# Attention loop by group, key block and head, with the four products of a key block back to back in four column quarters

## The chip, the cores and the metric

The kernel runs on one core of a Trainium2 chip. A core has a matrix engine (TensorE, PE in the profile, with its weight loads shown as PEld), a vector engine (DVE), a scalar engine (ACT), a general engine (POOL), and a queue that issues transfers (SP). The metric is the device time in microseconds (us) of one execution; lower is better.

## The reference

A two-layer language-model tower over 16 sequences of 512 tokens, width 192. Layer 0 is a state-space block and a top-1 expert block; layer 1 is the attention block that the change touches, and a gated expert block. The part that matters:

```python
qkv = x @ W_qkv + b_qkv                                   # 12 heads of 16
q, k, v = (qkv[:, :, i].transpose(0, 2, 1, 3) for i in range(3))
scores = jnp.einsum('bhqd,bhkd->bhqk', q, k) / np.sqrt(D)
attn = jax.nn.softmax(scores, axis=-1)
out = jnp.einsum('bhqk,bhkd->bhqd', attn, v)
return out.reshape(B, S, E) @ W_out + b_out
```

## The kernel before

The program has three phases, one after another: the state-space block of all sequences (a loop over 16 sequences of 64 steps each), the sorted experts of layer 0, and layer 1. Layer 1 is a loop of 16 rounds, one sequence (`b`) each, and in a round the attention comes first and the experts after it. The engines have their own instruction lists, each executed in the written order, and signal each other with counting semaphores. Nothing reorders the work: the order of the loops in the source is the order on each engine.

In a round, the attention of 12 heads (`HEADS`), in 3 groups (`HG`) of 4 heads (`HPG`), goes through these steps:

- `scores` (line 1724 on PE): a product of queries and keys of one head and one block of 128 queries (`TC` = 4 blocks), into one of two banks of psY. DVE takes the negative maximum of each row (`maximum`, L1330) and frees the bank. Heads 3 to 7 are done ahead of the loop, heads 8 to 11 inside its first four turns.
- After the last head of a group DVE splits the maxima into three bf16 parts (`split_maxima`), PE transposes them (`transpose_maxima`, L1750, written to partitions 0 to 11), ACT copies them (`copy_maxima`, L993), and SP carries them through DRAM into three more rows of the queries (L602 writes, L604 reads).
- The loop proper: `scores_less_maximum` (L1758) makes scores less the maximum, keys on partitions and 512 queries on columns, into one of three banks of psW; ACT takes the exponential into a quarter of the tile pT (L1002), of which there are two; `weighted_values` (L1766) multiplies it with the values. The product's output has 32 partitions (16 values, a column of ones that gives the row sum, and zeros), and goes to quarter `32 * (hd % 4)` of bank psB or psC (by group). Over the four key blocks of a head the product accumulates there.
- After a group DVE copies psB or psC into `og` (L1377).

Operands of `scores` and `scores_less_maximum` are bf16; those of `weighted_values` are fp32, and the profile shows two matmul records (two passes) for each such product. So of 48 products of a round there are 96 records.

Within the loop the next sequence's work is also started: DVE adds the layer-0 experts' result (`add_experts`), normalises it (`moments`, `normalise`, with one POOL instruction, L655), PE transposes it after turn 6 (`front_transposes`, L1477), ACT copies that after turn 7 (`copy_transposed`, L813), PE projects the queries in turn 9 (`project`, L1705), and DVE splits those (`split_first`, `split_rest`) ahead of the `og` copy of group 1.

Of the kernel before, what the change touches and what calls it, by code (L numbers as in the profile page):

```python
# [12 lines left out]
ACT = mybir.ActivationFunctionType  # L13
# [5 lines left out]
TC = T // P  # L19
# [13 lines left out]
HEADS, HD = 12, 16  # L33
HPG, HG = 4, 3
# [24 lines left out]
MAXIMA_AFTER = {0: 1, 4: 2}  # L59
# [12 lines left out]
def tower(nc, tok, emb, pos, in_w, conv_w, conv_b, xproj_w, xproj_dt, a_log, dt_bias, d_skip, out_w,  # L72
# [3 lines left out]
    with ctx:  # L76
# [728 lines left out]
        def _(act):  # L805
# [182 lines left out]
            with act.Fori(0, NB) as b:  # L988
                def copy_maxima(g):
                    act.wait_ge(nm_tr.sem, nm_tr.at(b, g + 1))  # L990
                    if g >= 1:
                        act.wait_ge(nm_out.sem, nm_out.at(b, 16 * g))
                    act.activation(nm_T[:], psY[0:3 * HPG, 2, 0:T // 2].bitcast(BF16), ACT.Copy).then_inc(nm_c.sem, 1)  # L993

                copy_maxima(0)
                for hd in range(HEADS):
                    for c in range(TC):
                        q = hd * TC + c
                        act.wait_ge(s2.sem, s2.at(b, q + 1))
                        if hd >= 2 and c == 0:  # L1000
                            act.wait_ge(pv.sem, pv.at(b, hd - 1))
                        act.activation(pT[hd % 2][:, c, :], psW[:, q % 3, :], ACT.Exp).then_inc(pexp.sem, 1)  # L1002
                    if hd in MAXIMA_AFTER:
                        copy_maxima(MAXIMA_AFTER[hd])
                    if hd == 7:
                        copy_transposed(n3, b + 1, 0, xqT, front_banks)
                copy_transposed(n4, b, 0)
                copy_transposed(n4, b, 1)
                act.wait_ge(gate_mm.sem, gate_mm.at(b, 1))
                act.activation(gate_s[:], psY[:, 0, 0:TC * E].rearrange("p (c e) -> p c e", c=TC), ACT.Tanh,  # L1010
                               scale=0.5).then_inc(gate_tanh.sem, 1)
                for e in range(E + 1):
                    act.wait_ge(fp.sem, fp.at(b, e + 1))
                    if e >= 3:
                        act.wait_ge(fsilu.sem, fsilu.at(b, e - 2))
                    act.activation(th[:, e % 3, :], psW[:, e % 2, :], ACT.Tanh, scale=0.5).then_inc(ftanh.sem, 1)  # L1016
# [451 lines left out]
        def _(pe):  # L1468
# [271 lines left out]
            with pe.Fori(0, NB) as b:  # L1740

                def transpose_maxima(g):
                    split_up = in_register(pe, nm_step.at(b, 5 * (g + 1)))
                    pe.wait_ge(pool_set.sem, POOL_SETS)
                    if g >= 1:
                        pe.wait_ge(nm_c.sem, in_register(pe, nm_c.at(b, g)))
                    pe.wait_ge(nm_step.sem, split_up)
                    nm_ps = psY[0:3 * HPG, 2, 0:T // 2].bitcast(BF16)
                    for c in range(TC):
                        mm = pe.transpose(nm_ps[:, c * P:(c + 1) * P], nm_p[:, c, g, :, :].rearrange("p r h -> p (r h)"), identb[:])  # L1750
                    mm.then_inc(nm_tr.sem, 1)

                def scores_less_maximum(hd, c):

                    q = hd * TC + c
                    if q >= 3:
                        pe.wait_ge(pexp.sem, pexp.at(b, q - 2))
                    pe.matmul(psW[:, q % 3, :], ks[0:99, hd, c * P:(c + 1) * P], qs[0:99, hd, :],  # L1758
                              start=True, stop=True).then_inc(s2.sem, 1)

                def weighted_values(hd, kc):
                    g, r = hd // HPG, 32 * (hd % HPG)
                    pe.wait_ge(pexp.sem, pexp.at(b, TC * hd + kc + 1))
                    if hd == 8 and kc == 0:
                        pe.wait_ge(og_c.sem, og_c.at(b, 1))
                    mm = pe.matmul((psB, psC)[g % 2][r:r + 32, :], vA[:, kc, hd, :], pT[hd % 2][:, kc, :],  # L1766
                                   start=(kc == 0), stop=(kc == TC - 1))
                    if kc == TC - 1:
                        mm.then_inc(pv.sem, 1)


                for hd in range(EARLY_HEADS, 2 * HPG):
                    for c in range(TC):
                        scores(b, hd, c)
                    if hd == HPG:
                        transpose_maxima(0)
                pe.wait_ge(v_ready.sem, v_ready.at(b, TC))
                for hd in range(HEADS):
                    if hd % HPG == 0:
                        pe.wait_ge(nm_sent.sem, nm_sent.at(b, 16 * (hd // HPG + 1)))  # L1780
                    for c in range(TC):
                        scores_less_maximum(hd, c)
                        if hd < HPG:
                            scores(b, hd + 2 * HPG, c)
                        if hd >= 1:
                            weighted_values(hd - 1, c)

                        if hd == 9:
                            project(b + 1, 0, c)
                    if hd in MAXIMA_AFTER:  # L1790
                        transpose_maxima(MAXIMA_AFTER[hd])
                    if hd == 6:
                        front_transposes(b + 1)
                for kc in range(TC):
                    weighted_values(HEADS - 1, kc)
                pe.wait_ge(og_c.sem, og_c.at(b, HG))
                pe.wait_ge(qk_step.sem, qk_step.at(b + 1, 2))
                o_bank = (psY[:, 0], psY[:, 1], psY[:, 2], psC[:])
                for c in range(TC):
                    for g in range(HG):  # L1800
                        mm = pe.transpose(o_bank[c][:, g * P:(g + 1) * P], og[:, g, c * P:(c + 1) * P], ident[:])
                    mm.then_inc(og_tr.sem, 1)
                pe.wait_ge(a_norm.sem, a_norm.at(b, 2 * TC))
                transposes(n4, xn)
                pe.wait_ge(n4.T.sem, n4.T.at(b, KT))
                for c in range(TC):
                    for k in range(KT):
                        mm = pe.matmul(psY[:, c // 2, (c % 2) * D:(c % 2 + 1) * D], xnT[:, k, c * P:(c + 1) * P],
                                       wo_sb[:, k, :], start=(k == 0), stop=(k == KT - 1))
                    if c % 2:  # L1810
                        mm.then_inc(ao.sem, 1)

                for step in range(KT * KT):
                    project(b + 1, 1, step)
                project_values()
                pe.wait_ge(n4.xn.sem, n4.xn.at(b, TC))
                transposes(n4, xn)
                pe.wait_ge(n4.T.sem, n4.T.at(b, 2 * KT))
                logits(gate_w_sb, gate_mm.sem, psY[:, 0, :])

                def expert_out2(e):
                    pe.wait_ge(fhid.sem, fhid.at(b, e + 1))
                    if e >= 1:
                        pe.wait_ge(facc.sem, facc.at(b, TC * e))
                    for c in range(TC):
                        mm = pe.matmul(psY[:, 1 + c // 2, (c % 2) * D:(c % 2 + 1) * D],  # L1826
                                       hid[e % 2][:, c * P:(c + 1) * P], f2_sb[:, e, :], start=True, stop=True)
                    mm.then_inc(fout.sem, 1)

                pe.wait_ge(v_ready.sem, v_ready.at(b + 1, TC))  # L1830
                pe.wait_ge(gate_tanh.sem, gate_tanh.at(b, 1))
                for e in range(E + 1):
                    if e >= 2:
                        pe.wait_ge(fhid.sem, fhid.at(b, e - 1))
                    h2 = psW[:, 2, :] if e % 2 == 0 else psY[:, 0, :]
                    for w, dst in ((f1_sb, psW[:, e % 2, :]), (f3_sb, h2)):
                        for k in range(KT):
                            mm = pe.matmul(dst, w[:, k, e, :], xnT[:, k, :], start=(k == 0), stop=(k == KT - 1))  # L1838
                    mm.then_inc(fp.sem, 1)
                    if e == EARLY_EXPERT:  # L1840
                        laid_out(b + 1)
                    for hd, c in early_tiles(e):
                        scores(b + 1, hd, c)
                    if e >= 1:
                        expert_out2(e - 1)
                expert_out2(E)
# [37 lines left out]
```

## Time and profile before

| | us |
|---|---|
| median of 3 runs | 8759.74 |
| lowest, highest | 8747.69, 8762.98 |
| profiled execution, device time | 8757.83 |
| its span, first to last instruction | 8755.9 |

Busy shares over the span: PE 78%, DVE 79%, ACT 43%, POOL 47%. They are means over three phases of different kinds: the state-space phase takes about the first 60% of the span, and layer 1 about the last 31%. For a change inside the attention loop only rows of that loop tell anything. Times in the rows count from the first instruction; the loop of the first round begins at 6055.28 us.

### The profile page before, as it was taken

What the parts mean: (1) busy time and instruction counts of PE and PEld (TensorE: products, weight loads), DVE (VectorE), ACT (ScalarE), POOL (GpSimd) and SP (SyncE); (2) the same over time, 40 slices, a digit from 0 to 9 for tenths busy, and PEclk for the clock granted to TensorE, in tenths of its full rate; (3) what the DMA queues carried; (4) which work ended last, traced back from release to release, by engine and by line L of the source; (5) the groups of instructions that cost most, each with busy time, mean ns of one, the idle gap of its engine ahead of it and who ended that gap; (6) DMA issues with size and microseconds to landing.
All of it is one profiled execution on the core that took longest, in us unless ns stands there. A gap on an engine that the chain in (4) does not pass through costs nothing.

```text
span 8755.9 us, 73805 instructions
## 1 busy us (share of the span) xinstructions
PE 6849.9 (78%) x17282; PEld 2792.9 (32%) x17283; DVE 6877.0 (79%) x7290; ACT 3746.2 (43%) x6177; POOL 4092.5 (47%) x1618
## 2 busy tenths in 40 slices
PE   5777777777777777777777777597889888888988
PEld 2232233223223323223223222362333332333333
DVE  5999999999999999999999999223554555455455
ACT  3555555555555555555555555132112222222221
POOL 5777777777677677777777776120000000000000
PEclk8999888989998989989988989798888888988988
DMA  2232333233333323233232332311211121121111
GB/s 79 105 106 104 106 104 106 104 104 106 105 104 105 106 105 105 103 105 106 103 105 105 106 104 90 85 37 34 36 24 26 28 33 28 25 36 25 25 32 30
DMA packets 289225, 675.19 MB, mean 77 GB/s; under 512 B 30163, under 2 KB 148947, under 8 KB 288867
## 3 DMA queue, kind: packets, MB, share of 16 engines
q1 hardware_dynamic: 279075, 652.03, 24.7%
q0 software_dynamic: 9792, 20.10, 0.7%
q14 instruction: 342, 2.80, 0.1%
q8 instruction: 16, 0.26, 0.0%
HBM read 619.26 MB, written 52.76 MB: 77 GB/s over the span
## 4 chain that ended last, share of the span: by engine, by line
issue 60%; DVE 27%; PE 8%; POOL 3%; DMA 1%; SPq 1%; DVEq 1%; ACT 0%; POOLq 0%; ACTq 0%
DVE state L1165 12%; DVE state L1162 7%; DVE state L1172 5%; PE psW L1657 2%; POOL drive L742 1%; PE psY L1602 1%; PE psY L1667 1%; PE psC L1657 1%; POOL dt_next L700 1%; DMA rows_bc<-bc_dram 1%; PE psY L1596 1%; POOL u L751 1%; DVE xc L1091 0%; DVE gz L1099 0%; PE psB L1568 0%
## 5 line engine op out<-in xcount | busy, mean ns | idle before, releaser
L1602 PE MATMUL psY<-state,ident 128*128 128x512 f32 x6144 | 3360.9, 691 | 1364.6 <-DVE state L1172 1363.6
L742 POOL TENSOR_TENSOR drive<-u,rows_bc 128x1536 f32<-128x1536 f32 x1024 | 3522.5, 3441 | 1353.9 <-DVE state L1165 1347.2
L1162 DVE TENSOR_TENSOR_SCAN state<-psW,drive 128x1024 f32<-128x1024 f32 x1024 | 2337.8, 2283 | 102.1 <-POOL drive L742 78.9
L1602 PEld LDWEIGHTS psY<-state,ident 128*128 128x128 f32 x6144 | 1239.1, 214 | 3354.8 <-DVE state L1172 2092.9
L905 ACT ACTIVATE psW<-dt,a_neg 128x511 f32<-128x511 f32 x2048 | 1330.4, 682 | 1403.9 <-DVE state L1162 1398.9
L1172 DVE TENSOR_TENSOR state<-state,psC 128x1536 f32<-128x1536 f32 x1024 | 1771.0, 1730 | 0.8 <-ACT psC L917 0.8
L655 POOL TENSOR_TENSOR rstd<-vare,neg_half 128x4 f32<-128x4 f32 x33 | 33.3, 1008 | 2685.4 <-DVE vare L1057 2685.4
L1165 DVE TENSOR_TENSOR_SCAN state<-psW,drive 128x512 f32<-128x512 f32 x1024 | 1227.1, 1198 | 0.0
L917 ACT ACTIVATE psC<-rows_bc 128x512 f32<-128x512 f32 x1024 | 615.8, 601 | 906.7 <-DVE state L1172 906.7
L1002 ACT ACTIVATE pT<-psW 128x512 f32<-128x512 f32 x768 | 458.0, 596 | 738.0 <-PE psW L1758 738.0
L909 ACT ACTIVATE psW<-dt,a_neg 128x511 f32<-128x511 f32 x1024 | 686.4, 670 | 0.0
L1330 DVE TENSOR_REDUCE neg_max<-psY 128x1 f32<-128x512 f32 x576 | 383.6, 689 | 257.5 <-PE psY L1724 196.6
L1766 PE MATMUL psB<-pT,vA 128*32 128x512 f32 x1024 | 524.7, 619 | 0.0
L1838 PE MATMUL psW<-xnT,f_sb 96*128 96x512 f32 x896 | 454.8, 652 | 33.6 <-DVE vA L1325 33.6
L1724 PE MATMUL psY<-ks,qs 96*128 96x512 bf16 x576 | 304.0, 541 | 139.3 <-DVE neg_max L1330 139.3
L1016 ACT ACTIVATE th<-psW 128x512 f32<-128x512 f32 x144 | 86.0, 597 | 757.7 <-PE psW L1838 499.8
L1301 DVE TENSOR_SCALAR qk_f<-psY,bqk_sb 96x512 f32<-96x512 f32 x34 | 25.4, 747 | 446.8 <-PE psY L1705 446.8
L1255 DVE SCALAR_TENSOR_TENSOR xt_sl<-xt_th,psW 128x512 f32<-128x512 f32 x72 | 49.6, 688 | 351.5 <-ACT xt_th L956 351.5
L1758 PE MATMUL psW<-qs,ks 99*128 99x512 bf16 x768 | 319.9, 417 | 0.0
L1451 DVE SCALAR_TENSOR_TENSOR sl<-th,psW 128x512 f32<-128x512 f32 x144 | 99.1, 688 | 221.0 <-ACT th L1016 220.8
L1766 PE MATMUL psC<-pT,vA 128*32 128x512 f32 x512 | 267.6, 605 | 0.0
L1444 DVE SCALAR_TENSOR_TENSOR h<-psY,cw,h 128x192 f32<-128x192 f32 x576 | 199.7, 409 | 83.0 <-PE psY L1826 83.0
(264 smaller groups left out, 5973.6 us busy)
## 6 DMA issues: line engine op xcount, KB each, us to landing
rows_bc<-bc_dram SPq DMA_DIRECT2D x1024, 512.0 KB, 3.6
parts_dram<-parts SPq DMA_DIRECT2D x34, 576.0 KB, 3.7
qs<-parts_dram SPq DMA_DIRECT2D x102, 192.0 KB, 6.0
ks<-parts_dram SPq DMA_DIRECT2D x102, 192.0 KB, 12.2
xt_in<-x_sorted SPq DMA_DIRECT2D x72, 96.5 KB, 1.9
h_in<-h_dram SPq DMA_DIRECT2D x17, 384.0 KB, 3.5
y_in<-y_tok SPq DMA_DIRECT2D x17, 384.0 KB, 4.1
h_dram<-h SPq DMA_DIRECT2D x16, 384.0 KB, 4.6
```

The source lines that it names most:

```text
L742: pool.tensor_tensor(drive[n % 2][:], u[:], rows_bc[n % ROWS_AHEAD][:, 0, :].unsqueeze(1).to_broadcast([P, M3, T]), ALU.mult).then_inc(dri ...
L905: last = act.activation(psW[:, m, 1:T], dt[:, m, 1:T], ACT.Exp, scale=a_neg[:, m, n:n + 1])
L909: act.activation(psW[:, 2, 1:T], dt[:, 2, 1:T], ACT.Exp, scale=a_neg[:, 2, n:n + 1]).then_inc(decayed_b.sem, 1)
L917: act.activation(psC[:], rows_bc[i][:, 1, :], ACT.Copy).then_inc(c_copied.sem, 1)
L1002: act.activation(pT[hd % 2][:, c, :], psW[:, q % 3, :], ACT.Exp).then_inc(pexp.sem, 1)
L1162: dve.tensor_tensor_scan(flat(state[n % RING])[:, 0:2 * T], psW[:, 0:2, :].rearrange("p m t -> p (m t)"), flat(drive[n % 2])[:, 0:2 * T], ...
L1165: dve.tensor_tensor_scan(state[n % RING][:, 2, :], psW[:, 2, :], drive[n % 2][:, 2, :], 0.0, ALU.mult, ALU.add).then_inc(scanned_b.sem, 1)
L1172: dve.tensor_tensor(state[n % RING][:], state[n % RING][:], psC[:].unsqueeze(1).to_broadcast([P, M3, T]), ALU.mult).then_inc(weighed_s.sem, 1)
L1330: dve.tensor_reduce(neg_max[:, c, hd:hd + 1], scores_bank(hd, c), AX.X, ALU.max, negate=True).then_inc(mx.sem, 1)
L1602: mm = pe.matmul(psY[:, m, :], ident[:], state[n % RING][:, m, :], start=False, stop=(n == NS - 1), skip_group_check=True)
L1766: mm = pe.matmul((psB, psC)[g % 2][r:r + 32, :], vA[:, kc, hd, :], pT[hd % 2][:, kc, :], start=(kc == 0), stop=(kc == TC - 1))
L1838: mm = pe.matmul(dst, w[:, k, e, :], xnT[:, k, :], start=(k == 0), stop=(k == KT - 1))
```

## The change

The loop over heads and key blocks becomes a loop over turns. Before, turn `hd` covered the four key blocks of one head, and after each `scores_less_maximum` of that head came one product of the head before it. Now turn `4 * group + key block` covers the four heads of one group at one key block: first the four `scores_less_maximum` (and, in the first four turns, the four `scores`; in turn 9, the four steps of `project`), then the four products of the turn before, of four heads, one right after the other. Each of the four writes its own quarter of 32 partitions. They wait once, for all four exponentials, and signal once. A turn is 4 exponentials and 4 products as before, the counts of all semaphores stay, and what hangs on the turn number (transposes of maxima after turns 0 and 4, front transposes after 6, copies after 7, projection in 9) keeps its number.

```diff
@@ scalar engine
-                for hd in range(HEADS):
-                    for c in range(TC):
-                        q = hd * TC + c
+                for turn in range(HG * TC):
+                    for r in range(HPG):
+                        q = turn * HPG + r
                         act.wait_ge(s2.sem, s2.at(b, q + 1))
-                        if hd >= 2 and c == 0:
-                            act.wait_ge(pv.sem, pv.at(b, hd - 1))
-                        act.activation(pT[hd % 2][:, c, :], psW[:, q % 3, :], ACT.Exp).then_inc(pexp.sem, 1)
+                        if turn >= 2 and r == 0:
+                            act.wait_ge(pv.sem, pv.at(b, turn - 1))
+                        act.activation(pT[turn % 2][:, r, :], psW[:, q % 3, :], ACT.Exp).then_inc(pexp.sem, 1)
@@ matrix engine
-                def weighted_values(hd, kc):
-                    g, r = hd // HPG, 32 * (hd % HPG)
-                    pe.wait_ge(pexp.sem, pexp.at(b, TC * hd + kc + 1))
-                    if hd == 8 and kc == 0:
+                def weighted_values(turn):
+                    g, kc = turn // TC, turn % TC
+                    pe.wait_ge(pexp.sem, pexp.at(b, HPG * (turn + 1)))
+                    if turn == 2 * TC:
                         pe.wait_ge(og_c.sem, og_c.at(b, 1))
-                    mm = pe.matmul((psB, psC)[g % 2][r:r + 32, :], vA[:, kc, hd, :], pT[hd % 2][:, kc, :],
-                                   start=(kc == 0), stop=(kc == TC - 1))
-                    if kc == TC - 1:
-                        mm.then_inc(pv.sem, 1)
+                    for r in range(HPG):
+                        mm = pe.matmul((psB, psC)[g % 2][32 * r:32 * r + 32, :], vA[:, kc, HPG * g + r, :], pT[turn % 2][:, r, :],
+                                       start=(kc == 0), stop=(kc == TC - 1))
+                    mm.then_inc(pv.sem, 1)
...
-                    for c in range(TC):
-                        scores_less_maximum(hd, c)
-                        if hd < HPG:
-                            scores(b, hd + 2 * HPG, c)
-                        if hd >= 1:
-                            weighted_values(hd - 1, c)
-                        if hd == 9:
-                            project(b + 1, 0, c)
+                    for r in range(HPG):
+                        scores_less_maximum(turn, r)
+                        if turn < TC:
+                            scores(b, turn + 2 * HPG, r)
+                        if turn == 9:
+                            project(b + 1, 0, r)
+                    if turn >= 1:
+                        weighted_values(turn - 1)
...
-                for kc in range(TC):
-                    weighted_values(HEADS - 1, kc)
+                weighted_values(HG * TC - 1)
```

## Rows read from the trace of the kernel before

**Rows 1.** The page's first line.
```profile
span 8755.9 us, 73805 instructions
```
**Rows 2.** Loop of first and last round: length, busy of PE, PEld, DVE, ACT, POOL, clock.
```profile
6055.28:6128.36 73.08, 72.73 (x185) 14.12 (x183) 25.83 (x57) 30.46 (x52) 1.01 (x1) 0.95 0.07 20
8600.50:8674.10 73.60, 73.24 (x185) 14.17 (x183) 25.84 (x58) 30.46 (x52) 1.01 (x1) 0.94 0.07 19
```
**Rows 3.** Timeline, one step of turn 11: start, length, engine, line, operands, idle before.
```profile
6121.78 0.39 PE L1758 MATMUL psW<-qs,ks 99*128 99x512 bf16 x1
6122.10 1.05 PE L1766 MATMUL psB<-pT,vA 128*32 128x512 f32 x2
6122.21 0.60 ACT L1002 ACTIVATE pT<-psW 128x512 f32<-128x512 f32 x1 [0.62 <-PE psW L1758]
6123.08 0.39 PE L1758 MATMUL psW<-qs,ks 99*128 99x512 bf16 x1
```
**Rows 4.** Timeline, the last five products of the first and of the last round.
```profile
6124.70 0.14 PEld L1766 LDWEIGHTS psB<-pT,vA 128*32 128x32 f32 x4 [0.23 <-issue]
6124.70 3.63 PE L1766 MATMUL psB<-pT,vA 128*32 128x512 f32 x10
...
8670.43 3.63 PE L1766 MATMUL psB<-pT,vA 128*32 128x512 f32 x10
```
**Rows 5.** Timeline, transposes of maxima after turn 4, beside a product of head 3.
```profile
6083.75 0.62 PE L1766 MATMUL psB<-pT,vA 128*32 128x512 f32 x1
6083.76 0.39 PE L1750 MATMUL psY<-identb,nm_p 128*12 128x128 bf16 x4
```
**Rows 6.** Timeline, one step of turn 1 to 3, with a score and its maximum.
```profile
6064.38 0.39 PE L1758 MATMUL psW<-qs,ks 99*128 99x512 bf16 x1
6064.61 0.38 PE L1724 MATMUL psY<-ks,qs 96*128 96x512 bf16 x1
...
6065.03 0.69 DVE L1330 TENSOR_REDUCE neg_max<-psY 128x1 f32<-128x512 f32 x1 [0.82 <-PE psY L1724]
6065.90 0.39 PE L1758 MATMUL psW<-qs,ks 99*128 99x512 bf16 x1
```
**Rows 7.** Timeline, the beginning of turn 1, at the lower clock.
```profile
6059.85 0.61 PE L1758 MATMUL psW<-qs,ks 99*128 99x512 bf16 x1
...
6060.81 1.92 PE L1766 MATMUL psB<-pT,vA 128*32 128x512 f32 x2
```
**Rows 8.** Timeline of DVE, from the last maximum to the next sequence's normalised rows.
```profile
6078.67 0.69 DVE L1330 TENSOR_REDUCE neg_max<-psY 128x1 f32<-128x512 f32 x1 [0.82 <-PE psY L1724]
...
6085.49 1.25 DVE L1062 TENSOR_SCALAR xn<-h_in,mv,rstd 128x192 f32<-128x192 f32 x4 [1.12 <-POOL rstd L655]
```
**Rows 9.** Timeline of the SP queue, the two transfers of group 2's maxima.
```profile
6085.59 0.33 SPq L602 DMA_DIRECT2D nm_dram<-nm_T  x1
6086.96 0.27 SPq L604 DMA_DIRECT2D qs<-nm_dram  x1
```
**Rows 10.** Timeline, front transposes (round 1) and their two copies on ACT (round 4).
```profile
6095.11 1.08 PE L1477 MATMUL psY<-ident,xn 128*96 128x128 f32 x8
...
6610.24 1.07 ACT L813 ACTIVATE xqT<-psY 96x512 f32<-96x512 f32 x2
```
**Rows 11.** Timeline, one step of the projection in turn 9.
```profile
6107.70 1.10 PE L1705 MATMUL psY<-xqT,wq_sb 96*96 96x512 f32 x2
6108.64 0.38 PE L1758 MATMUL psW<-qs,ks 99*128 99x512 bf16 x1
```
**Rows 12.** Timeline of DVE, from the projection's second half to the copy of group 1.
```profile
6115.51 0.75 DVE L1301 TENSOR_SCALAR qk_f<-psY,bqk_sb 96x512 f32<-96x512 f32 x1 [3.70 <-PE psY L1705]
...
6120.85 0.68 DVE L1377 COPY og<-psC 128x512 f32<-128x512 f32 x1
```
**Rows 13.** Two stretches, ahead of and behind the loop; columns as in rows 2.
```profile
6040.00:6054.00 14.00, 10.27 (x21) 1.99 (x21) 12.18 (x23) 0.59 (x1) 0.00 (x0) 0.50 0.01 2
6128.40:6148.40 20.00, 14.33 (x84) 11.37 (x84) 13.45 (x36) 2.35 (x5) 1.01 (x1) 1.00 0.01 2
```

More of the change, by code:

```diff
@@ L995, in _ @@
                 copy_maxima(0)
-                for hd in range(HEADS):
-                    for c in range(TC):
-                        q = hd * TC + c
+                for turn in range(HG * TC):
+                    for r in range(HPG):
+                        q = turn * HPG + r
                         act.wait_ge(s2.sem, s2.at(b, q + 1))
-                        if hd >= 2 and c == 0:
-                            act.wait_ge(pv.sem, pv.at(b, hd - 1))
-                        act.activation(pT[hd % 2][:, c, :], psW[:, q % 3, :], ACT.Exp).then_inc(pexp.sem, 1)
-                    if hd in MAXIMA_AFTER:
-                        copy_maxima(MAXIMA_AFTER[hd])
-                    if hd == 7:
+                        if turn >= 2 and r == 0:
+                            act.wait_ge(pv.sem, pv.at(b, turn - 1))
+                        act.activation(pT[turn % 2][:, r, :], psW[:, q % 3, :], ACT.Exp).then_inc(pexp.sem, 1)
+                    if turn in MAXIMA_AFTER:
+                        copy_maxima(MAXIMA_AFTER[turn])
+                    if turn == 7:
                         copy_transposed(n3, b + 1, 0, xqT, front_banks)
@@ L1751, in transpose_maxima, with scores_less_maximum @@
                     mm.then_inc(nm_tr.sem, 1)
-                def scores_less_maximum(hd, c):
-                    q = hd * TC + c
+                def scores_less_maximum(turn, r):
+                    q, hd, c = turn * HPG + r, HPG * (turn // TC) + r, turn % TC
                     if q >= 3:
@@ L1777, in _ @@
                 pe.wait_ge(v_ready.sem, v_ready.at(b, TC))
-                for hd in range(HEADS):
-                    if hd % HPG == 0:
-                        pe.wait_ge(nm_sent.sem, nm_sent.at(b, 16 * (hd // HPG + 1)))
-                    for c in range(TC):
-                        scores_less_maximum(hd, c)
-                        if hd < HPG:
-                            scores(b, hd + 2 * HPG, c)
-                        if hd >= 1:
-                            weighted_values(hd - 1, c)
-                        if hd == 9:
-                            project(b + 1, 0, c)
-                    if hd in MAXIMA_AFTER:
-                        transpose_maxima(MAXIMA_AFTER[hd])
-                    if hd == 6:
+                for turn in range(HG * TC):
+                    if turn % TC == 0:
+                        pe.wait_ge(nm_sent.sem, nm_sent.at(b, 16 * (turn // TC + 1)))
+                    for r in range(HPG):
[6 more added lines that the diff above has]
+                        weighted_values(turn - 1)
+                    if turn in MAXIMA_AFTER:
+                        transpose_maxima(MAXIMA_AFTER[turn])
+                    if turn == 6:
                         front_transposes(b + 1)
-                for kc in range(TC):
-                    weighted_values(HEADS - 1, kc)
+                weighted_values(HG * TC - 1)
                 pe.wait_ge(og_c.sem, og_c.at(b, HG))
```

## The prediction

> **What bounds the kernel now.** The page's span comes first, 8755.9 us [rows 1]; the profiled execution's own time is 8757.83 us, 2 us more, and the median of the runs is 8759.74, another 2 us. I sum against 8757.8. The change lies wholly in the attention loop of layer 1, so the next view is the table of stretches over that loop, from its first score to the copy of the last group: 73.08 us in the first round and 73.60 in the last [rows 2], with 16 rounds some 1174 us, 13% of the span. In it PE is busy in all but 0.4 us, ACT for 30.46 us and DVE for 25.83. So PE's own list sets the length of the loop. Nothing else can be hiding it, and time taken off PE there is worth its full amount until ACT or DVE or a hand-over takes its place.
>
> The timeline of one step shows what PE does: a score (L1758) starts at 6121.78, its product (L1766) at 6122.10, the next score at 6123.08 [rows 3]. A step takes 1.30 us, 0.32 for the score and 0.98 for the product's two passes, and a turn of four steps 5.20. ACT's exponential takes 0.60 of each 1.30 and then waits. The product fills only 32 of 128 columns of the array, and its neighbours are always full-width scores, so nothing can run beside it.
>
> There is one place in the trace where two products of different heads stand back to back: the end of the loop, where the last product of head 10 (quarter 2) is followed by the four of head 11 (quarter 3). The merged row has 10 passes in 3.63 us [rows 4]. Were each pass to follow the one before it, 0.62 us for the last and nine equal slots before it would give slots of 0.33 us. But in one quarter, accumulating, a step of a pair is 1.05 - 0.62 = 0.43 [rows 3, 5]. At 0.43, 3.63 us is 7 x 0.43 + 0.62: eight passes long, not ten. Two passes of head 10 ran beside two of head 11. The weight loads say the same: the first four, two of each head, all lie within 0.14 us [rows 4]. The last round ends with the same row [rows 4]. A second place agrees: transposes that write 12 partitions of quarter 0 start 0.01 us after a pass of head 3 in quarter 3, and are done within it [rows 5].
>
> **The change, part by part.** Work per round is the same: 48 scores, 48 exponentials, 48 products, 16 early scores. What moves is the order, and with it which work can overlap.
>
> *Products.* If four quarters overlap as two do, a block of four products costs what one costs now, 0.98, and I add 0.02 for three further starts of under 0.01 each [rows 5]: 1.00 us, where four cost 3.92. Bounds: no less than 0.98, and no more than all eight passes in line (below).
>
> *Turns 4 to 8, 10 and 11.* The four scores stand in a row, and there are three banks of psW, so the fourth waits for the exponential of the first. That is a new wait with no work in front of it, and the products are queued behind it on PE: score to exponential 0.43 (6121.78 to 6122.21), exponential 0.60 [rows 3], some 0.05 for the signal back (0.43 less the score's 0.39 is 0.04), then score to product 0.32 and the block 1.00. Sum 2.40 us for 5.20. ACT needs 4 x 0.60 = 2.40 for the same turn: it is now as late as PE, which is the floor of this stage.
>
> *Turns 2 and 3.* Four early scores are interleaved with DVE's maxima on two banks. Score to maximum is 0.42, a maximum 0.69 [rows 6]. In a turn the first early score starts at 0.23, its maximum runs 0.65 to 1.34, the second 1.34 to 2.03, so the fourth score starts at 2.08 with the second's bank; 0.32 later, at 2.40, the products, at 3.40 the turn ends, and DVE finishes the fourth maximum by 3.42. Before, four steps of 1.52 (6064.38 to 6065.90) made 6.08 [rows 6].
>
> *Turn 0 and turn 1.* Turn 0 has no products and stays: turn 1 starts 4.57 us into the loop [rows 2, 7]. Turn 1 begins at the low clock: two scores take 0.96 and a product 1.92 [rows 7]. Four pairs 3.8; the block lies between 1.00 and 1.92, and I take 1.4, since the clock rises about then: 5.2.
>
> *What stands at fixed turns.* After turn 4, four transposes: 0.39 us [rows 5], no longer under a product of another quarter, so charged. After turn 6, front transposes: 1.08 [rows 10]. They wait for DVE's chain from the last maximum, 7.38 us (6079.36 to 6086.74) [rows 8]. After turn 7 ACT's two copies, 1.07 [rows 10], push ACT back and so turn 8. Turn 9: a step of projection is 0.94 from its start to the next score [rows 11], and 4 x (0.32 + 0.94) + 1.00 = 6.04.
>
> The new clock of the loop, in us from its start: turn 1 at 4.57, turn 2 at 9.8, 3 at 13.2, 4 at 16.6, 5 at 19.4 (with 0.39), 6 at 21.8, 7 at 25.3 (with 1.08), 8 at 27.7, 9 at 31.2 (with 1.07), 10 at 37.2, 11 at 39.6. In turn 11 the four exponentials follow one another from 0.43 to 2.83; products at 2.88, done after 1.05, copied at 3.96 or so. Loop end 43.5 us for 73.1: 29.6 us less.
>
> *What is late next.* Three hand-overs must still fit. (a) Last maximum at 16.6, plus 7.38 is 24.0; the front transposes want it at 24.2: it just fits, and a late one costs PE as much as it is late, with everything behind it. (b) Group 2's maxima: transposes at about 19.0, the first transfer 1.83 later (6083.76 to 6085.59), the second 1.37 after that [rows 5, 9], so issued at 22.2; turn 8 wants it landed at 27.7. 5.5 us are left for the landing, which no row shows alone; the first transfer landed and was followed within 1.37. The SP queue has nothing else in that stretch but the two fetches, issued as early as before. (c) DVE's split of the queries, from the projection's second half to the copy of group 1 done, takes 6.02 [rows 12]; started 1.1 after the last step of projection (35.3) it ends at 42.4, ahead of the last copy at 43.4.
>
> *Sum.* 16 x 29.6 = 474 us; 8757.8 - 474 = 8284. Bounds of this case alone: with 2.7 us less per round (transposes hidden, copies hidden, turn 1 at the high clock) 8241; with 2 us more for late hand-overs 8316. I forecast 8280 us.
>
> **The rivals.**
>
> *Two at a time.* Rows 4 show two quarters overlapping, not four. If only two stream together, a block is two pairs: 0.86 longer, 12 blocks, 10.3 us a round, 165 in all: about 8450. For it: four fp32 streams out of memory at once are nowhere in the trace. Against: two run with no loss at all.
>
> *Passes in written order.* If a pass may not start ahead of one written before it, head A's second pass holds back head B's first, and a block is five slots of 0.43, not two: 3 x 0.43 = 1.29 more, 12 x 16 times, 248 us: about 8530. Against: the end of the loop would then have nine slots and last 0.43 longer than its 3.63 [rows 4].
> The Trainium skill ("TensorE: Matmul & The Clock Gate", The mechanism) states that matmuls start and end in strict program order; with two-pass products that would be this rival, and the trace does not agree: 3.63 us is eight passes.
>
> *The low clock.* The loop now runs at 0.94 to 0.95 of the full clock, the loss at its beginning, where turn 1 still runs at the low level [rows 2, 7]. New are waits of some 0.3 us in each turn. Of two stretches with PE alike busy, 10.27 of 14 us and 14.33 of 20, one was at 0.50 (1.2 GHz) and one at 1.00 (2.4 GHz) [rows 13]: the first lies among the maxima ahead of the loop, the second came straight from the full loop. I take it that a loop at 2.4 GHz stays there; if it fell to 1.2 GHz after turn 3, a turn costs 0.64 + 0.60 + 0.05 + 0.48 + 1.92 = 3.69, 1.3 more in seven turns, and 5.6 more in turn 9: 14.7 us a round, 235 in all: 8515; for half of it about 8400.
>
> *The products stay in line, loads hidden.* The change would then not do what it is written for: a block is 7 x 0.43 + 0.55 = 3.56, 2.56 more than in the forecast, 12 times 30.7 us, and the gain of 29.6 is gone: 8760 to 8780. For it only that four are more than two.
>
> *Slower.* If a weight load in another quarter had to wait for the running pass to end, each pass would cost its whole 0.62 and a load of up to 0.14 [rows 4, 5]: a block of eight is 6.1 us, 5.1 more than 1.00, 12 x 16 times about 980 us against the 474: some 9260. It becomes slower as soon as a block takes over 1.00 + 29.6 / 12 = 3.5 us. Against: at the loop's end four loads lie within 0.14 us, two of them for the other quarter while a pass streams.
> The Trainium skill states in the same section that a weight load overlaps a running matmul only when the row group differs; the four products share all rows, so by it this rival would hold. The trace does not agree, by those loads of 0.14 us.
>
> **How the numbers follow.** Overlap of four at the full clock 0.70 (8280); two at a time 0.08 (8450); written order 0.04 (8530); low clock 0.09 (8400 to 8515); in line 0.05 (8770); slower 0.04 (9260). The range runs from 8215, below the best sum of the forecast's own case, to 8450, which takes in two at a time and the milder half of the low clock; what is left out is 0.04 + 0.05 + 0.05 + 0.04, under 0.2. A measurement of this kernel can tell about 0.2%, 17 us, from no change. Faster by more: the first four cases and a little of the fifth, 0.92; within: most of the fifth, 0.04; slower: the last, 0.04.
>
> **What would show it.** In the changed trace, the eight passes of a turn merge to one row of about 1.1 us, with eight loads near its start, and the next score 1.00 after it. A turn from 4 on takes 2.40, its exponentials nearly end to end; turns 2 and 3 take 3.4, with maxima nearly end to end; the loop takes 43 to 44 us in every round, and the rest of a round stays. I am wrong in size if the block is 1.9 (two at a time) or 2.3 (written order); if the loop's clock is well under 0.9; if the front transposes or turn 8's first score show an idle time ended by DVE or a transfer; and wrong in kind if the block is over 3.5.

## The result and the profile after

The changed kernel takes 8248.66 us (median of 4 runs, 8244.91 to 8264.26), the kernel before 8760.21 beside it; the ratio is 0.9424, with a 95% interval of 0.9409 to 0.9439. The medians lie 512 us apart and by themselves give 0.9416, inside that interval. In two later sets beside other kernels it took 8256.5 and 8256.8, ratios 0.9422 [0.9408, 0.9435] and 0.9424 [0.9411, 0.9437]. The forecast was 8280, the range 8215 to 8450.

The head of the page after. The span is 493 us shorter than in [rows 1].

```profile
span 8262.5 us, 73789 instructions
PE 6296.3 (76%) x17282; PEld 2729.0 (33%) x17283; DVE 6868.0 (83%) x7290; ACT 3699.7 (45%) x6177; POOL 4092.3 (50%) x1618
```

The same two stretches as in [rows 2], from the first score of the loop to the copy of the last group, in the first and the last round: window, length, then busy time of PE, PEld, DVE, ACT and POOL, granted clock, DMA share, GB/s.

```profile
6055.22:6096.92 41.70, 38.00 (x185) 10.17 (x183) 25.30 (x58) 27.61 (x52) 1.01 (x1) 0.90 0.09 27
8135.90:8178.20 42.30, 38.69 (x185) 10.17 (x183) 25.30 (x57) 27.61 (x52) 1.01 (x1) 0.88 0.08 25
```

The loop takes 41.70 us where it took 73.08, and 42.30 where it took 73.60: 31.3 us less, which would be 501 in 16 rounds. Counted over all 16 loops it is 499; the stretches behind them are 5 us longer in this execution (more on these below), and the span lost 493. The same 185 matmul records and 183 loads are in it. PE is no longer busy all the time; it waits some 3.6 us in a loop. The clock's mean is lower mostly because the slow beginning is now a larger part of the loop; it also lasts a little longer, 8.5 to 10.1 us where it ended after 6.3 to 9.5.

A turn from the second half of the loop (timeline: start, length, engine, line, operands, idle before; the product is line 1768 in this kernel). It answers to [rows 3].

```profile
6080.35 2.06 ACT L1002 ACTIVATE pT<-psW 128x512 f32<-128x512 f32 x4 [1.31 <-PE psW L1758]
6081.01 0.39 PE L1758 MATMUL psW<-qs,ks 99*128 99x512 bf16 x1 [0.34 <-ACT pT L1002]
6081.33 0.16 PEld L1768 LDWEIGHTS psC<-pT,vA 128*32 128x32 f32 x8 [0.23 <-issue]
6081.33 1.07 PE L1768 MATMUL psC<-pT,vA 128*32 128x512 f32 x8
...
6082.33 0.82 PE L1758 MATMUL psW<-qs,ks 99*128 99x512 bf16 x3
```

Eight passes of four products last 1.07 us, no longer than the two of one product did (1.05), all eight weight loads lie within 0.16 us, and the next turn's scores start 1.00 us after the block. The fourth score stands alone: it waited 0.34 us for an exponential. That is the wait that the change brings.

A turn with early scores, for [rows 6]: DVE's four maxima are one row now, with 0.82 us of idle time before them, where each had 0.82 of its own.

```profile
6067.87 0.39 PE L1758 MATMUL psW<-qs,ks 99*128 99x512 bf16 x1
6068.51 2.49 DVE L1330 TENSOR_REDUCE neg_max<-psY 128x1 f32<-128x512 f32 x4 [0.82 <-PE psY L1724]
6070.18 1.06 PE L1768 MATMUL psB<-pT,vA 128*32 128x512 f32 x8
6071.18 0.82 PE L1758 MATMUL psW<-qs,ks 99*128 99x512 bf16 x3
```

And the hand-over that the prediction called the next to be late, for [rows 8, 10]: DVE's rows are done at 6077.12 + 1.25 = 6078.37, PE comes to the front transposes at 6078.94.

```profile
6077.12 1.25 DVE L1062 TENSOR_SCALAR xn<-h_in,mv,rstd 128x192 f32<-128x192 f32 x4 [1.12 <-POOL rstd L655]
6078.94 1.08 PE L1477 MATMUL psY<-ident,xn 128*96 128x128 f32 x8
```

### The profile page after: what moved, and what is told of

The parts are those of the page before. It is cut to its first block, busy times and chain, and to the rows that moved or that the text cites. A ratio compares the mean times of both kernels' runs of the same rounds, so it can differ in the third digit from the quotient of the medians.

```text
span 8262.5 us, 73789 instructions
## 1 busy us (share of the span) xinstructions
PE 6296.3 (76%) x17282; PEld 2729.0 (33%) x17283; DVE 6868.0 (83%) x7290; ACT 3699.7 (45%) x6177; POOL 4092.3 (50%) x1618
## 4 chain that ended last, share of the span: by engine, by line
issue 57%; DVE 28%; PE 8%; POOL 3%; DMA 1%; SPq 1%; DVEq 1%; ACT 0%; POOLq 0%; ACTq 0%
DVE state L1165 13%; DVE state L1162 8%; DVE state L1172 5%; PE psW L1657 2%; POOL drive L742 1%; PE psY L1602 1%; PE psY L1667 1%; PE psC L1657 1%; POOL dt_next L700 1%; DMA rows_bc<-bc_dram 1%; PE psY L1596 1%; POOL u L751 1%; DVE xc L1091 0%; DVE gz L1099 0%; PE psB L1680 0%
## 5 line engine op out<-in xcount | busy, mean ns | idle before, releaser
L1002 ACT ACTIVATE pT<-psW 128x512 f32<-128x512 f32 x768 | 413.0, 601 | 316.8 <-PE psW L1758 316.8
L1758 PE MATMUL psW<-qs,ks 99*128 99x512 bf16 x768 | 289.8, 425 | 46.9 <-ACT pT L1002 46.9
L1837 PEld LDWEIGHTS psW<-xnT,f_sb 96*128 96x128 f32 x896 | 188.7, 216 | 225.8 <-issue 187.4
L1825 PE MATMUL psY<-f_sb,hid 128*128 128x192 f32 x1152 | 231.5, 348 | 27.2 <-DVE h L1444 27.2
L1825 PEld LDWEIGHTS psY<-f_sb,hid 128*128 128x128 f32 x1152 | 211.7, 204 | 63.5 <-DVE h L1444 31.9
```

Source lines behind the costliest of these rows:

```text
L1002: act.activation(pT[turn % 2][:, r, :], psW[:, q % 3, :], ACT.Exp).then_inc(pexp.sem, 1)
```

## The experiments

**One quarter for all four.** Is it the quarters, or the new order with fewer switches between wide scores and narrow products? Everything of the change stays but the place of the outputs: the four products of a turn all write the quarter of their key block, so four heads are summed.

```diff
-mm = pe.matmul((psB, psC)[g % 2][32 * r:32 * r + 32, :], ..., start=(kc == 0), stop=(kc == TC - 1))
+mm = pe.matmul((psB, psC)[g % 2][32 * kc:32 * kc + 32, :], ..., start=(r == 0), stop=(r == HPG - 1))
```

> The changed kernel's order in all things, but the four products of a turn write one and the same quarter (that of the key block), so heads are summed together and the output is not the reference's; counts, sizes and waits stay. Theory (the gain is the overlap of four column quarters): the eight passes of a block run in line, 8 x 0.43 + 0.12 = 3.56 us for 1.00, so 2.56 more in 12 blocks and 16 rounds, 491 us: about 8740 us, nearly all of the gain lost. Rival (the gain is the new order, fewer switches between wide scores and narrow products): stays at about 8250.

Measured: 8711.82 us, ratio to before 0.9946 [0.9929, 0.9963]. Timeline of a block:

```profile
6077.59 3.62 PE L1768 MATMUL psB<-pT,vA 128*32 128x512 f32 x8
6081.15 0.82 PE L1758 MATMUL psW<-qs,ks 99*128 99x512 bf16 x3
```

The block is 3.62 us for 1.07, and the next score 3.56 after its start, as priced. Of the 0.0576 of the ratio that the change gains, 0.0054 is left: that part is the order's, the rest needs the quarters.

**The order by heads, with like beside like.** The kernel before, with its heads and quarters, only that the four scores of a turn stand ahead of the four products of the head before. Those four accumulate in one quarter.

```diff
-                        if hd >= 1:
-                            weighted_values(hd - 1, c)
                         if hd == 9:
                             project(b + 1, 0, c)
+                    if hd >= 1:
+                        for kc in range(TC):
+                            weighted_values(hd - 1, kc)
```

> The kernel before with its order by heads and its quarters, but with the four scores of a turn ahead of the four products of the head before. Those four accumulate in one quarter. Theory (only quarters overlap): a block of eight passes in line, 3.6 us, a turn of about 5.0 for 5.2: 8710 to 8740, as with one quarter. Rival (grouping like with like brings the gain): 8250 to 8500.

Measured: 8710.37 us, ratio 0.9946 [0.9930, 0.9961], with the same block:

```profile
6086.71 3.62 PE L1766 MATMUL psC<-pT,vA 128*32 128x512 f32 x8
```

Two different orders of heads with all products of a block in one quarter give the same time. Standing back to back is worth 0.5% by itself.

**The new order without neighbours.** The four quarters, but each product behind a score, waiting for its own exponential alone.

```diff
...
+                        if turn >= 1:
+                            weighted_values(turn - 1, r)
                         if turn == 9:
                             project(b + 1, 0, r)
-                    if turn >= 1:
-                        weighted_values(turn - 1)
...
```

> The changed kernel's order of heads and its four quarters, but each product stands behind a score again, as before the change. Theory (products overlap only when nothing full-width stands between them): a step is 1.30 us again, a turn 5.20, the whole about 8760 us, ratio to before 0.998 to 1.002. Rival (a product in another quarter can run on beside the score that follows it): a step falls toward the exponential's pace, the whole between 8300 and 8500.

Measured: 8741.58 us, ratio 0.9982 [0.9972, 0.9992]. The step is what it was, 1.30 us between products; the last row is the end of the loop, which answers to [rows 4].

```profile
6085.25 1.04 PE L1767 MATMUL psC<-pT,vA 128*32 128x512 f32 x2
6086.23 0.39 PE L1758 MATMUL psW<-qs,ks 99*128 99x512 bf16 x1
6086.55 1.04 PE L1767 MATMUL psC<-pT,vA 128*32 128x512 f32 x2
...
6121.00 1.90 PE L1767 MATMUL psB<-pT,vA 128*32 128x512 f32 x10
```

Quarters alone do nothing while a full-width score stands between them. The small gain that is there has its place in the one spot where products still touch: the ten passes at the loop's end take 1.90 us where they took 3.63, 1.73 less. Four of the ten are for quarter 3, and 1.90 is four slots of 0.43 and the end of the last pass. In the profiled execution the 16 loops are 27 us shorter, close to 16 times 1.73; the medians show 17, as executions of this kernel range from 8729 to 8752. It is the change in miniature.

**Two quarters, A, B, A, B and A, A, B, B.** How far does the overlap go, and does the order inside a block count? Two quarters for the four products, pairs of heads summed.

```diff
+o = 32 * (2 * (kc % 2) + r % 2)      # A, B, A, B; with r // 2: A, A, B, B
+mm = pe.matmul((psB, psC)[g % 2][o:o + 32, :], vA[:, kc, HPG * g + r, :], pT[turn % 2][:, r, :], ...)
```

> The four products of a turn use two quarters in the order A, B, A, B; pairs of heads are summed together, so the output is not the reference's. Theory (each quarter takes its own passes in turn, quarters are independent): a block is four slots of 0.43 in length, 1.86 us, 0.86 more than with four quarters, 165 us in 12 blocks and 16 rounds: about 8415. Rival (a pass may not start ahead of one written before it): five slots, 1.29 more, about 8500.

> As the run with two quarters, but in the order A, A, B, B; the output is not the reference's either. Theory of independent quarters: the same 1.86 us a block and about 8415, for the order within the block does not matter. Rival (passes start in written order): B starts only with the fourth pass of A, seven slots, 2.15 more than with four quarters, about 8660.

Measured: 8387.96 us, ratio 0.9577 [0.9558, 0.9597], and 8395.73 us, ratio 0.9586 [0.9567, 0.9605], two executions of each. A block of the first, then one of the second:

```profile
6081.41 1.91 PE L1769 MATMUL psC<-pT,vA 128*32 128x512 f32 x8
```

```profile
6080.02 1.92 PE L1769 MATMUL psC<-pT,vA 128*32 128x512 f32 x8
```

One, two and four quarters: 3.62, 1.91 and 1.07 us for the same eight passes. That is 8, 4 and 2 slots of 0.43 and some 0.2 at the end. And the order does not matter: in A, A, B, B the first pass of B cannot have waited for A's four, or the block would be seven slots long. So the description of the kernel before is too strict where it says that nothing reorders the work: PE's list is in written order, but passes for a free quarter start ahead of passes that are written before them.

In all these runs the products of one quarter also add up in one place, and no run has them in one quarter and in different banks. The pace of 0.43 is not that of adding up, though. In the changed kernel the fp32 products of a projection with 96 output columns go to psB and then to psC, and the first pass for psC starts four slots of 0.43 after the first for psB, across the change of bank:

```profile
6241.26 1.88 PE L1705 MATMUL psB<-xqT,wk_sb 96*96 96x512 f32 x4
6242.98 1.88 PE L1705 MATMUL psC<-xqT,wk_sb 96*96 96x512 f32 x4
```

**The block in the middle of the turn.** The chain of a turn is score, exponential, fourth score, block. If the block stood after the second score, the exponential would run beside it.

```diff
-                    if turn >= 1:
-                        weighted_values(turn - 1)
+                        if turn >= 1 and r == 1:
+                            weighted_values(turn - 1)
```

> The changed kernel, but the block of products of the turn before stands after the second score of a turn instead of after the fourth. In the changed kernel a turn from 4 on is a chain of 2.47 us: score, exponential (which frees a bank of psW), fourth score, block. Theory (that chain, and not ACT, sets the turn; exponentials start 0.48 apart, so ACT needs only 1.92): now the block waits for the last exponential of the turn before, 1.08 after its score, takes 1.00, and two scores of 0.22 follow, 2.30 a turn, 0.17 less in seven turns; in turns 1 to 3 the block covers DVE's maxima, 2.97 for 3.33, 0.35 less in three. 2.2 us a round, 36 in all: about 8213, 0.4% faster than the change. Rival (ACT's 0.60 a piece, 2.40 a turn, is the floor, or the new wait gives it all back): 8245 or more.

Measured: 8271.75 us, ratio 0.9448 [0.9431, 0.9465]; the change itself in the same set, as expected there,

> The changed kernel itself, beside the others of this set: about 8250 us, ratio to before 0.941 to 0.944.

took 8256.5. So it is 15 us slower, not 36 faster. Timeline of two blocks and of the front transposes:

```profile
6077.31 1.07 PE L1768 MATMUL psC<-pT,vA 128*32 128x512 f32 x8
6078.31 0.82 PE L1758 MATMUL psW<-qs,ks 99*128 99x512 bf16 x3
...
6079.87 1.06 PE L1768 MATMUL psC<-pT,vA 128*32 128x512 f32 x8
...
6082.55 1.08 PE L1477 MATMUL psY<-ident,xn 128*96 128x128 f32 x8 [1.07 <-DVE xn L1062]
```

Two things went wrong. Block to block is 2.56 us, not 2.30: after the block come two scores, and the second's exponential queues behind the first's. Block 1.00, score to exponential 0.43, the first's pace 0.48, the second's length 0.60, the signal 0.05: 2.56. I had left out the 0.48 between two exponentials. And two early scores of a turn now stand behind the block, so the last maximum started 16.1 to 16.8 us into nearly all loops for 15.0 to 15.8, DVE's chain ended later, and PE waited 1.07 us for it.

**The same, with the block in the middle only from turn 4 on.** This takes the second fault away and leaves the first.

```diff
+                        if turn >= 1 and r == (HPG - 1 if turn < TC else 1):
+                            weighted_values(turn - 1)
```

> The changed kernel itself, beside the next one: about 8255 us.

> The changed kernel, with the block after the second score only from turn 4 on; in turns 1 to 3 it stands after the fourth, as in the change. With the block in the middle everywhere, turns 5, 7 and 10 took 2.1, 2.0 and 1.9 us for 2.6, 2.5 and 2.5, but the last maximum came 1.4 us later and PE waited 1.1 us for the normalised rows. Theory (that hand-over took the gain): with the maxima back in their place the rows are ready at 23.1 us of the loop, PE comes at about 22.6 and waits 0.5; turns 7 and 10 keep 0.5 each: 0.8 to 1.2 us a round less than the change, 13 to 19 in all, 8236 to 8242. Rival (the gain in the turns is only apparent, the block being put ahead of two scores of its turn): 8255, no difference.

Measured: the change 8256.82, this 8250.89, ratios to before 0.9424 [0.9411, 0.9437] and 0.9423 [0.9409, 0.9436]: no difference. The blocks are 2.56 to 2.57 apart, as in the run before:

```profile
6073.79 1.07 PE L1768 MATMUL psB<-pT,vA 128*32 128x512 f32 x8
...
6076.36 1.06 PE L1768 MATMUL psC<-pT,vA 128*32 128x512 f32 x8
...
6078.92 1.06 PE L1768 MATMUL psC<-pT,vA 128*32 128x512 f32 x8
```

The rival of the expectation held in the time: the turns that had looked short, 5, 7 and 10, are those whose first score came late, behind transposes or the projection. From block to block a plain turn lost 0.09 (2.56 for 2.47). Where transposes or ACT's copies stand, in turns 5, 7 and 8, blocks came closer (2.56, 3.03 and 2.56 for 2.82, 3.38 and 2.91), and at the loop's end most of that was lost again, as PE waits 0.96 us ahead of the last block. Of two loops whose clock rises 8.5 us after the start, this one's is 0.3 us shorter (41.3 for 41.6); that would be 5 us in 16 rounds, less than executions of one kernel differ by. The 15 us that the first version lost are gone with the maxima back in their place.

**The front transposes one turn earlier.** Does the hand-over from DVE just fit, as the prediction said?

```diff
-                    if turn == 6:
+                    if turn == 5:
                         front_transposes(b + 1)
```

> The changed kernel with the front transposes after turn 5 instead of after turn 6, all else the same. In the changed kernel DVE's normalised rows are done 0.5 us before PE comes to the transposes. Theory (that hand-over just fits, and PE, in order, loses what it comes too early): PE comes there one turn, 2.5 us, earlier and waits 1.9 us in each round with nothing behind it to run, 30 us in all: about 8280, 0.4% slower than the change. Rival (the wait is taken back in later turns, as ACT and DVE catch up): 8250, no difference.

Measured: 8323.88 us, ratio 0.9499 [0.9486, 0.9512], 67 us slower than the change for 30 expected. The first row is the wait in the first round, the second the same in the second round, and the third a stretch behind it (columns as above):

```profile
6080.31 1.08 PE L1477 MATMUL psY<-ident,xn 128*96 128x128 f32 x8 [1.90 <-DVE xn L1062]
```

```profile
6221.60 1.94 PE L1477 MATMUL psY<-ident,xn 128*96 128x128 f32 x8 [1.89 <-DVE xn L1062]
```

```profile
6221.10:6227.90 6.80, 6.30 (x22) 2.49 (x23) 1.04 (x3) 2.11 (x5) 0.00 (x0) 0.50 0.00 0
```

The wait is 1.90 us, as priced, and nothing took it back. What was not priced is the clock: in 10 of the 16 rounds it fell to 1.2 GHz for 3.4 or 6.8 us around that wait, and the eight transposes took 1.94 us for 1.08. Rounds without the fall end the loop 43.5 to 44.9 us after its start, those with it 45.1 to 46.4, for 41.6 to 42.3 in nearly all rounds of the change. Against a loop of the change whose clock rises at the same place, the wait and a fall of 3.4 us cost 3.0 us, the wait and one of 6.8 some 4.3; without a fall it is 1.9. So ten falls make some 19 us and the waits 30. In four of the six rounds without a fall the clock rose only after 11.5 to 11.8 us, which is why these end at 44.8 to 44.9; one round in each of two executions of the change has this too. Where the rest of the 67 lies stays open. So the rival of the low clock is real, one idle stretch away from this loop.

## Why the prediction held, point by point

**The reading that decided it** was the end of the loop before [rows 4]: ten passes in the length of eight. It said that passes of two quarters run together, and the one step that no row showed, from two quarters to four, came out without loss: 1.07 us for the block, next score after 1.00, as forecast. The rivals of two at a time (a block of 1.86) and of written order (2.29) would have shown as 1.9 and 2.4, and did not; the run in A, A, B, B speaks against written order on its own. That it is the quarters, and needs neighbours, two runs with one quarter and one without neighbours show. The prices of these cases were somewhat high: two quarters cost 139 us more than the change where I had 165, one quarter 463 where I had 491.

The Trainium skill ("TensorE: Matmul & The Clock Gate", The mechanism) was weighed there for both a strict order of matmuls and loads that overlap only across row groups; neither holds for these two-pass products in column quarters: eight loads in 0.16 us, and 1.92 us for A, A, B, B.

**The turns.** Starts of turns in us from the loop's start, predicted, and read from the timeline of the first round:

| turn | 1 | 2 | 3 | 4 | 5 | 6 | 7 | 8 | 9 | 10 | 11 | end |
|---|---|---|---|---|---|---|---|---|---|---|---|---|
| predicted | 4.6 | 9.8 | 13.2 | 16.6 | 19.4 | 21.8 | 25.3 | 27.7 | 31.2 | 37.2 | 39.6 | 43.5 |
| measured | 4.6 | 9.3 | 12.6 | 16.0 | 18.6 | 21.3 | 24.6 | 27.1 | 30.0 | 35.4 | 37.9 | 41.7 |

A plain turn is 2.47 for 2.40 forecast, and turns 2 and 3 are 3.31 for 3.40. The chain in them is the one written down: first score, its exponential, fourth score, block. The 0.07 of a plain turn is the step from first score to exponential, 0.50 to 0.51 for 0.43; why it grew no run shows. Four terms were mis-sized by more. Together they make 1.4 of the 1.8 us by which the loop is shorter than the sum; the rest is differences of 0.1 and less in the other turns:

- Turn 9, 6.0 forecast, 5.4 measured. I took 0.94 from a step where a wide projection follows a narrow product; between score and projection, both wide, a step is 1.08, not 1.26:

```profile
6086.33 0.38 PE L1758 MATMUL psW<-qs,ks 99*128 99x512 bf16 x1
6086.55 1.02 PE L1705 MATMUL psY<-xqT,wq_sb 96*96 96x512 f32 x2
6087.40 0.38 PE L1758 MATMUL psW<-qs,ks 99*128 99x512 bf16 x1
```

- Turn 8, 3.5 forecast, 2.9 measured. ACT's two copies were charged in full at 1.07, but ACT had slack. I had put it at 4 x 0.60 = 2.40 a turn, "as late as PE". That is wrong: exponentials in a row start 0.48 apart, and four take 2.06 us from first start to last end, 1.92 of ACT's time. ACT was never the floor. The trace of before had no two of them back to back in the rows that I used, but the two copies of [rows 10] showed the same and I did not read it: 1.07 us together, where one lasts 0.59. The Trainium skill ("ScalarE: Activation LUTs", What ACT_TABLE_LOAD costs) states that such instructions in a row overlap by about 93 ns; here it is 0.60 - 0.48 = 0.12.
- Turn 1, 5.2 forecast, 4.8 measured: its eight scores took 3.53 us for 3.8, and its block, in the rise of the clock as assumed, 1.24 for 1.4.
- Turn 5, 2.4 forecast, 2.6 measured: ACT's copy of the maxima (0.59) stands ahead of its exponentials in ACT's list, which I had not charged.

Turns 2 and 3 are shorter for the same reason as turn 8: I put DVE's maxima end to end at 0.69, and in a row they start 0.60 apart (four take 2.49 us, in the row above).

**The hand-overs** all fitted. DVE's rows are ready 0.57 us before PE wants them (0.2 was forecast); moved one turn up, the wait appears at 1.90. The transfers of the maxima and the split of the queries show no wait of PE. The copy of group 1 is done (6095.79) before the last two blocks are (6094.60 + 2.21), and DVE then waits 1.09 for them, about as forecast:

```profile
6094.60 2.21 PE L1768 MATMUL psB<-pT,vA 128*32 128x512 f32 x16
6095.11 0.68 DVE L1377 COPY og<-psC 128x512 f32<-128x512 f32 x1
...
6096.88 0.69 DVE L1377 COPY og<-psB 128x512 f32<-128x512 f32 x1 [1.09 <-PE psB L1768]
```

**The low clock** did not come: after its rise the loop of the change runs at 2.4 GHz to the end, in all 16 rounds. The assumption behind it was that a loop at 2.4 GHz stays there. It held with the change's own waits of 0.34 to 0.78 us, and in all 16 rounds of the run with the block in the middle, where one wait is 1.07. It did not hold in 10 of 16 rounds with the early transposes, where that wait is 1.9.

**The rest of a round** was said to stay. It does within its spread: what stands behind the 16 loops sums to 1518 us before, and to 1524, 1502 and 1522 in three executions of the change. The same 265 matmul records behind the loop of the second round, in two executions of the change:

```profile
6233.10:6330.30 97.20, 77.38 (x265) 43.10 (x265) 64.22 (x150) 8.31 (x15) 1.01 (x1) 0.84 0.25 39
```

```profile
6236.40:6331.00 94.60, 75.85 (x265) 42.52 (x265) 64.20 (x150) 8.31 (x15) 1.01 (x1) 0.87 0.24 40
```

The shorter one had the higher clock, 0.87 for 0.84. Such differences from round to round make up the 20 us by which whole runs of this kernel differ, and they are why the measured gain is not exactly 16 times the loop's. What decides where the low stretches fall was not tried.

## What to carry to other kernels

In this kernel a product with 32 output columns left room beside it for three more, and whether neighbours could use it was decided by the order of the instructions: products for different column quarters had to stand together with nothing full-width between them, while their order among themselves did not matter. Look for the one place in the trace of the old kernel where two such products already touch (a loop's end, a transpose beside a product) and count slots there; that one row carried this forecast. Then build the new turn as a chain of hand-overs from rows, and keep in mind that instructions in a row on one engine can start closer together than each one lasts.

## What the runs showed of the hardware

- Eight passes of four fp32 products (128 rows, 32 columns, 512 moving columns each) take 3.62 us in one column quarter, 1.91 in two and 1.07 in four: 0.43 a slot, with no loss to four moving streams at once.
- Passes for one quarter that are written behind four passes of another do not wait for them: A, A, B, B takes 1.92 us, A, B, A, B 1.91, and eight passes in one quarter 3.62.
- A full-width score between such products keeps them apart: with one in between, the step stays at 1.30 us, as in the kernel before.
- Exponentials of 128 x 512 last 0.60 us each and start 0.48 apart in a row; DVE's maxima of the same size last 0.69 and start 0.60 apart.
- A wait of 1.9 us between the matmuls of a loop at 2.4 GHz came with 3.4 or 6.8 us at 1.2 GHz in 10 of 16 rounds; the kernel is 67 us slower, of which the waits make 30 and the low clock around them some 19.
